# Last refinement of a feed-forward stage, block by block, with weights in homes of their own

**Profiler page.** The page is one execution under the profiler, slowest core; times in us unless marked ns, Lnnn a source line. Parts: engine busy times, 40 slices in busy tenths (PEclk is TensorE's granted clock), DMA queues, the critical chain, the costliest instruction groups (busy, mean ns, idle before and its releaser), DMA issues.

```text
span 2272.0 us, 50893 instructions; the slowest of 8 cores (2257.1 to 2272.0 us)
## 1 busy us (share of the span) xinstructions
PE 1982.2 (87%) x17328; PEld 1183.1 (52%) x17328; DVE 1176.0 (52%) x1771; ACT 1744.6 (77%) x2158; POOL 242.1 (11%) x404
## 2 busy tenths in 40 slices
PE   4779989999999999999888976888989898988974
PEld 3556656566565656655333443364646455554632
DVE  4643333333434333344111766868686868676770
ACT  3569989999999999999999355767575766667551
POOL 2011020110201102010112320000000000000011
PEclk9999999999999999999999988999999999999997
DMA  7432030210303102010357661125454646453566
GB/s 176 136 45 53 11 64 11 34 51 12 69 7 48 40 8 60 7 44 11 45 94 67 191 231 48 29 93 175 120 186 116 203 123 195 112 177 102 177 172 162
DMA packets 158065, 210.40 MB, mean 93 GB/s; under 512 B 79792, under 2 KB 81840, under 8 KB 157824
## 3 DMA queue, kind: packets, MB, share of 16 engines
q1 hardware_dynamic: 105040, 156.57, 22.8%
q0 software_dynamic: 52784, 50.59, 13.3%
HBM read 202.36 MB, written 29.49 MB: 102 GB/s over the span
## 4 chain that ended last, share of the span: by engine, by line
PE 51%; ACT 24%; issue 12%; DVE 7%; DMA 2%; DVEq 2%; ACTq 1%; SPq 1%; POOLq 0%; POOL 0%
ACT Ab L671 20%; PE pf L1068 11%; PE pf L564 9%; PE pf L556 5%; PE pf L519 4%; PE pf L1223 4%; PE pf L1153 4%; PE pf L1158 3%; PE pf L534 3%; PE pf L1156 1%; PE pf L1154 1%; DMA ring<-s_fw 1%; PE pf L1150 1%; ACT T L1338 1%; DVE bst L695 1%
## 5 line engine op out<-in xcount | busy, mean ns | idle before, releaser
L671 ACT ACTIVATE Ab<-pf,nshift 128x1024 bf16<-128x1024 f32 x1024 | 1060.3, 1124 | 50.9 <-PE pf L564 21.1
L564 PE MATMUL pf<-Ab,Vp 64*128 64x512 bf16 x4096 | 640.0, 377 | 5.1 <-DVE Ssum L754 0.6
L556 PE MATMUL pf<-Qp,Kp 64*128 64x512 bf16 x2048 | 403.8, 378 | 58.8 <-ACT Ab L671 53.4
L1338 ACT ACTIVATE T<-pf 128x512 f32<-128x512 f32 x480 | 262.5, 598 | 97.5 <-PE pf L1158 76.0
L564 PEld LDWEIGHTS pf<-Ab,Vp 64*128 64x128 bf16 x4096 | 240.4, 93 | 112.7 <-issue 97.3
L556 PEld LDWEIGHTS pf<-Qp,Kp 64*128 64x128 bf16 x2048 | 123.2, 93 | 268.4 <-issue 216.1
L519 PE MATMUL pf<-XnT,wkq 64*128 64x256 bf16 x3072 | 234.5, 271 | 17.4 <-ACT XnT L648 7.5
L519 PEld LDWEIGHTS pf<-XnT,wkq 64*128 64x128 bf16 x3072 | 167.0, 94 | 76.6 <-issue 30.1
L534 PE MATMUL pf<-wv,XnT 64*128 64x256 bf16 x2048 | 159.6, 280 | 2.4 <-PE pf L534 2.1
L1153 PE MATMUL pf<-CW,HL 128*128 128x512 bf16 x480 | 139.4, 401 | 19.3 <-ACT T L1338 18.2
L725 DVE TENSOR_SCALAR Kp<-pf,qkvb_pp 128x512 bf16<-128x512 f32 x64 | 48.0, 749 | 168.3 <-PE pf L519 168.2
(11 more groups left out here) (236 smaller groups left out, 2630.8 us busy)
## 6 DMA issues: line engine op xcount, KB each, us to landing
ring<-s_fw SPq DMA_DIRECT2D x368, 256.0 KB, 4.9
xt<-xb SPq DMA_DIRECT2D x32, 512.0 KB, 4.9
f2f<-fw POOLq DMA_DIRECT2D x32, 256.0 KB, 3.2
rb<-s_rc SPq DMA_DIRECT2D x64, 128.0 KB, 2.9
hx<-xb SPq DMA_DIRECT2D x16, 512.0 KB, 5.7
out<-hx SPq DMA_DIRECT2D x16, 512.0 KB, 4.1
XI<-out SPq DMA_DIRECT2D x16, 512.0 KB, 5.9
XB<-out POOLq DMA_DIRECT2D x16, 512.0 KB, 4.0
```

The costliest lines, as they stand in the source:

```text
L556: mm = t.matmul(bank(2 * (p % 2) + a), Kp[j % 2][64 * a:64 * a + 64, kt * 128:(kt + 1) * 128], Qp[j % 2][64 * a:64 * a + 64, qb * 512:(qb ...
L564: mm = t.matmul(bank(4 + a), Vpw[64 * r:64 * r + 64, j % 4, kt, 64 * a:64 * a + 128], Abuf[p % 4][64 * r:64 * r + 64, a * 512:(a + 1) * 51 ...
L671: a.activation(out=Abuf[p % 4], in_=bank(2 * (p % 2), 2), func=AF.Exp, scale=0.125, bias=nshift[:, p // 32:p // 32 + 1]).then_inc(sem["a_e ...
L1338: a.activation(out=TS[slot][:, hf * 512:(hf + 1) * 512], in_=bank(n % 4), func=func) \
```

**Old kernel.**

| | before |
|---|---|
| time, median of 3 (us) | 2272.18 (2271.16 to 2272.53) |
| profiled execution: time, span of its slowest core (us) | 2273.68, 2272.0 |
| span of the eight cores (us) | 2257.1 to 2272.0 |
| granted TensorE clock, mean of a core | 0.962 to 0.967 |
| busy: PE, ACT, DVE (share of the span) | 87%, 77%, 52% |
| chain that ended last: PE, ACT, issue, DVE, DMA | 51%, 24%, 12%, 7%, 2% |
| ring loads (256 KB each) | 368 |

**Task.**

```python
for _ in range(2):                       # two iterations
    ctx = concat([integrated, v])
    shared_ctrl = gelu(ctx @ shared_w1 + shared_b1) @ shared_w2 + shared_b2
    ctrl = experts(ctx_e, flat_idx, expert_w1, expert_b1, expert_w2, expert_b2)
    ...                                  # sigmoid, softplus, weights of two experts
    halt = sigmoid(gelu(integrated @ halt_w1 + halt_b1) @ halt_w2 + halt_b2)
    integrated = integrated + halt * (x_next - integrated)
    v = v + halt * (v_next - v)
refined = gelu(integrated @ refine_w1 + refine_b1) @ refine_w2 + refine_b2
out = xf + integration_weight * refined
# outside: x = x + layernorm(out)
```

**Modification.** In the last group (LAST = 7) the second refinement layer of the former group runs for both blocks from one load of its 16 pieces, in banks 4 to 7, spread over the rounds 2 to 9 of part D; both its sums stand in the second iteration of block 1. Group 7's own 32 pieces each get a home: buffers that nothing reads any more at that time, and for the last eight the ring's own. SyncE issues these loads between the former group's pieces. The refinement of group 7 runs block by block: E of block 0 in sixteen tiles of 128 columns, F of block 0, E of block 1, F of block 1. The transposes of block 0's result stand in part D of block 1.

```diff
--- before.py
+++ after.py
@@ -974,8 +974,23 @@
     sems("d_xfT", "d_XI0", "d_XI1", "t_g", "a_g", "t_x", "v_x", "a_x", "v_oh", "v_ds", "a_w", "v_hm",
          "t_c", "a_c", "v_k", "v_st", "a_xi", "d_xb", "t_w", "v_f", "v_fs", "g_fs", "a_f",
          "d_out0", "d_out1", "v_one", "v_hc", "a_h")
+    sems("t_e", "a_e")
     for k in range(RING):
         sems("d_r%d" % k)
+    for k in range(8):
+        sems("d_l%d" % k)
+
+    LAST = NG - 1
+
+    def slots(x, n):
+        return [x[:, i * 1024:(i + 1) * 1024] for i in range(n)]
+
+    last_homes = (slots(xfT, 2) + slots(ew1b, 8) + slots(rw1b, 2) + slots(hw1b, 2) + slots(sw1b, 1) + slots(vT, 2)
+                  + [VB[0], VB[1], HL[0], HG[0]] + slots(MK, 2) + [HX]
+                  + [ring[:, (320 + i) % RING * 1024:(320 + i) % RING * 1024 + 1024] for i in range(8)])
+
+    def last_tile(f):
+        return pf[:, 2048 + 128 * f:2048 + 128 * f + 128]
 
 
 
@@ -1036,7 +1051,6 @@
             count_pass(g + 1, "h0", "v_x")
     count_pass(NG - 1, "j0", "a_x")
     count_pass(NG - 1, "j1", "a_x")
-    count_tiles(NG - 1, "E", range(16))
 
     def left(g, name):
         return pass_left[pass_no[g, name]]
@@ -1169,6 +1183,8 @@
                 if g >= 2 and 1 <= 6 * b + k < 9:
                     pieces_f(g - 2, 1, 2 * (6 * b + k - 1), 2)
 
+        spread_last = {2: (0, 2), 3: (2, 3), 4: (5, 3), 5: (8, 1), 6: (9, 1), 7: (10, 1), 8: (11, 2), 9: (13, 3)}
+
         def part_d(g, b):
             for k in range(9):
                 if b == 0 and k == 0:
@@ -1183,12 +1199,18 @@
                     route_turn(g + 1)
                 if b == 0 and k == 1:
                     halt(g, 1)
-                if g >= 1 and b == 0 and k >= 6:
+                if g == LAST and 9 * b + k in spread_last:
+                    pieces_both(*spread_last[9 * b + k])
+                if 1 <= g < LAST and b == 0 and k >= 6:
                     pieces_f(g - 1, 0, (0, 2, 5)[k - 6], (2, 3, 3)[k - 6])
-                if g >= 1 and b == 1 and k < 4:
+                if 1 <= g < LAST and b == 1 and k < 4:
                     pieces_f(g - 1, 0, 8 + 2 * k, 2)
                 if g + 1 < NG and b == 0 and k >= 5:
                     route_mask(g + 1, k - 5)
+                if g == LAST and b == 1 and k == 7:
+                    t.wait_ge(sem["v_f"], 2 * LAST)
+                    t.wait_ge(sem["v_k"], kop(LAST, 1, 0, "o"))
+                    flip(LAST, "j0", IB[0])
 
         def part_e(g):
             t.wait_ge(sem[left(g, "j0")[0]], left(g, "j0")[1])
@@ -1224,20 +1246,48 @@
                                   ring[:, base + hf * 512:base + hf * 512 + 512], start=False, stop=i == 15)
                 mm.then_inc(sem["t_w"], 1)
 
-        def last_pieces():
-            g = NG - 1
-            open_f(g, 0)
-            t.wait_ge(sem["a_c"], 60 * NG)
-            for hf in range(2):
-                t.matmul(bank(hf), row0, fb2_r[:, hf * 512:(hf + 1) * 512], start=True, stop=False)
-            for i in range(16):
-                r = 48 * g + 16 + i
+        def pieces_both(i0, n):
+            if i0 == 0:
+                t.wait_ge(sem["a_g"], tile_no[LAST - 1, "E", 15] + 1)
+                t.wait_ge(sem["a_g"], tile_no[LAST, "C", 1] + 1)
+                t.wait_ge(sem["v_f"], 2 * (LAST - 1))
+                for name in ("v1", "h1"):
+                    t.wait_ge(sem[left(LAST, name)[0]], left(LAST, name)[1])
+                for half in range(4):
+                    t.matmul(bank(4 + half), row0, fb2_r[:, half % 2 * 512:half % 2 * 512 + 512], start=True, stop=False)
+            for i in range(i0, i0 + n):
+                r = 48 * (LAST - 1) + 16 + i
                 t.wait_ge(sem["d_r%d" % (r % RING)], 16 * (r // RING + 1))
                 base = (r % RING) * 1024
                 for b in range(2):
                     for hf in range(2):
-                        mm = t.matmul(bank((4, 0)[b] + hf), hrTv[:, i, b * 128:(b + 1) * 128],
+                        mm = t.matmul(bank(4 + 2 * b + hf), hrTv[:, i, b * 128:(b + 1) * 128],
                                       ring[:, base + hf * 512:base + hf * 512 + 512], start=False, stop=i == 15)
+                mm.then_inc(sem["t_w"], 1)
+
+        def last_e(b):
+            t.wait_ge(sem[left(LAST, "j%d" % b)[0]], left(LAST, "j%d" % b)[1])
+            for f in range(16):
+                if b == 0 and f % 4 == 0:
+                    t.wait_ge(sem["d_l%d" % (f // 4)], 64)
+                for kc in range(8):
+                    mm = t.matmul(last_tile(f), last_homes[f][:, kc * 128:(kc + 1) * 128],
+                                  intTv[:, kc, b * 128:(b + 1) * 128], start=kc == 0, stop=kc == 7)
+                mm.then_inc(sem["t_e"], 1)
+
+        def last_f(b, i0, i1):
+            if i0 == 0:
+                if b == 0:
+                    t.wait_ge(sem["a_c"], 60 * NG)
+                for hf in range(2):
+                    t.matmul(bank(2 * b + hf), row0, fb2_r[:, hf * 512:(hf + 1) * 512], start=True, stop=False)
+            for i in range(i0, i1):
+                if b == 0 and i % 4 == 0:
+                    t.wait_ge(sem["d_l%d" % (4 + i // 4)], 64)
+                t.wait_ge(sem["a_e"], 16 * b + i + 1)
+                for hf in range(2):
+                    mm = t.matmul(bank(2 * b + hf), hrTv[:, i, b * 128:(b + 1) * 128],
+                                  last_homes[16 + i][:, hf * 512:(hf + 1) * 512], start=False, stop=i == 15)
                 mm.then_inc(sem["t_w"], 1)
 
         def flip_last(g):
@@ -1277,10 +1327,14 @@
             part_d(g, 1)
             if g + 1 < NG:
                 halt(g + 1, 0)
-        pieces_f(NG - 2, 1, 0, 16)
-        flip_last(NG - 1)
-        part_e(NG - 1)
-        last_pieces()
+        last_e(0)
+        last_f(0, 0, 12)
+        t.wait_ge(sem["a_e"], 16)
+        t.wait_ge(sem["v_k"], kop(LAST, 1, 1, "o"))
+        flip(LAST, "j1", IB[1])
+        last_f(0, 12, 16)
+        last_e(1)
+        last_f(1, 0, 16)
 
 
     def gelu(a, n, parts, dst, bias):
@@ -1375,6 +1429,8 @@
                     route_weight(g + 1)
                 if k == 2:
                     load_table(AF.Sigmoid)
+                if g == LAST and b == 1 and k == 7:
+                    turned(LAST, "j0", intTv, 0)
                 if g >= 2 and b == 0 and k in (4, 6):
                     finish(2 * (g - 2) + (k - 4) // 2)
                 if g + 1 < NG and b == 0 and k >= 5:
@@ -1426,10 +1482,16 @@
             if g + 1 < NG:
                 residual_in(g + 1, 0)
         load_table(AF.Gelu)
-        turned(NG - 1, "j0", intTv, 0)
-        turned(NG - 1, "j1", intTv, 1)
-        part_e(NG - 1)
-        for B in range(2 * NG - 4, 2 * NG):
+        for b in range(2):
+            for f in range(16):
+                a.wait_ge(sem["t_e"], 16 * b + f // 4 * 4 + 4)
+                a.activation(out=hrTv[:, f, b * 128:(b + 1) * 128], in_=last_tile(f), func=AF.Gelu,
+                             bias=fb1_pp[:, f:f + 1]).then_inc(sem["a_e"], 1)
+                if b == 1 and f in (3, 7):
+                    finish(2 * NG - 4 + f // 4)
+            if b == 0:
+                turned(LAST, "j1", intTv, 1)
+        for B in range(2 * NG - 2, 2 * NG):
             finish(B)
 
 
@@ -1519,7 +1581,7 @@
             if B >= 2:
                 v.wait_ge(sem["d_out%d" % (B % 2)], 16 * (B // 2))
             v.wait_ge(sem["d_xb"], 16 * (B + 1))
-            v.wait_ge(sem["t_w"], 16 * min(B + 1, 2 * NG - 1))
+            v.wait_ge(sem["t_w"], 16 * (B + 1 if B < 2 * LAST - 1 else B))
             v.scalar_tensor_tensor(FO[B % 2], XB, rs2[:, B:B + 1], ps, ALU.mult, ALU.add) \
                 .then_inc(sem["v_f"], 1)
 
@@ -1592,10 +1654,14 @@
 
             v.wait_ge(sem["v_k"], kop(g, 0, b, "x"))
             v.tensor_tensor(T[7], XI[b], mubc, ALU.subtract).then_inc(sem["v_k"], 1)
+            if b == 1 and g == LAST:
+                finish_sum(2 * (LAST - 1), bank(4, 2))
             v.wait_ge(sem["a_c"], 2 * r + 8)
             v.scalar_tensor_tensor(T[8], T[3], sw_ap, T[0], ALU.mult, ALU.mult).then_inc(sem["v_k"], 1)
             v.wait_ge(sem["a_c"], 2 * r + 10)
             v.scalar_tensor_tensor(M, T[3], sw_ap, M, ALU.mult, ALU.mult).then_inc(sem["v_k"], 1)
+            if b == 1 and g == LAST:
+                finish_sum(2 * (LAST - 1) + 1, bank(6, 2))
             v.wait_ge(sem["a_c"], 2 * r + 12)
             v.scalar_tensor_tensor(T[1], T[5], c1, T[1], ALU.mult, ALU.mult).then_inc(sem["v_k"], 1)
             v.wait_ge(sem["a_c"], 2 * r + 14)
@@ -1612,7 +1678,7 @@
             v.tensor_tensor(T[8], T[8], T[2], ALU.add).then_inc(sem["v_k"], 1)
             done("b2")
             v.tensor_tensor(M, M, T[5], ALU.add).then_inc(sem["v_k"], 1)
-            if b == 1 and g >= 1:
+            if b == 1 and 1 <= g < LAST:
                 finish_sum(2 * (g - 1), bank(4, 2))
             done("A2")
             v.tensor_tensor(T[8], T[8], T[7], ALU.mult).then_inc(sem["v_k"], 1)
@@ -1662,12 +1728,11 @@
```

(25 more changed lines are left out.)

**After the run.** Change in run time: -0.42%.

The changed kernel takes 0.9958 of the time before (95% interval 0.9942 to 0.9975), 9.5 us less of 2272.18, which is 2262.7 us. The ratios leave out executions in which the cores of one die showed a lower clock and took longer. The forecast of 2249 us, with a range of 2239 to 2260, stood for 23 us less: the direction was right, the size was not. The profiled execution took 2261.51 us; its slowest core, core 0, spans 2259.9 us.

A forecast was written before the change was run, and what follows sets the result against it. The prediction took the weight ring as the bound, 16.1 us on the chain. Last IB near 2207.5, block 14's sum at 2222.7 and 24.3 us more gave 2247 to 2249; it predicted 2249 us, range 2239 to 2260.

The forecast's parts named there:

- The kernel is bound there by the weight ring, 16.1 us of waits: Behind the last iteration, TensorE waits 5.33 us for former group's pieces and 10.74 us for the last group's second layer.
- 36 loads take some 29 us, so the waits go: Last group: refinement loads start some 50 us earlier; 9.4 MB at 323 GB/s, some 29 us; both waits go.
- its strongest way to a slower kernel: New loads crowd out former group's last pieces, TensorE stalls inside the iteration, layers run at half speed: 2279 us; slower 0.05.
- The last IB is 4.8 us later, for two sums and a reload: Block 1's second iteration: sums 5.9 us apart, 2.4 us hidden by vector operations; last IB from 2202.7 to near 2207.5.
- Block 1's layers follow the last IB, and from it to the end are some 40 us: Block 1: first layer starts near 2211.5, takes 8.4 us, then 1 us gelu, 7 us second layer: last product 2228.
- The end hangs on block 14's sum, which waits for block 12's output: Block 14's sum waits for block 12's output until 2222.7; 24.3 us from that sum, the end comes near 2247 to 2249.

**Why the prediction was wrong.**

The kernel became 0.42% faster, 9.5 us, where 23 us were forecast. **The main cause: the last second iteration, up to the last IB, became 19.3 us longer (46.8 to 66.1 us from its first product, medians of the cores), where the forecast allowed for 4.8 us.** What follows that IB became 28.6 us shorter (68.3 to 39.7 us), as forecast. So group 7's first layer began hardly earlier, at 55.2 us instead of 56.3. With nearly all of the home traffic taken away it began at 43.0 us.

The runs split the delay. Each row gives what an edit took off the last IB and off the start of block 0's first layer:

| part | last IB, us | first layer, us | shown by |
|---|---|---|---|
| the former group's last pieces stand behind home loads in SyncE's order | 6.6 | 5.7 | the same loads with the pieces first: 59.5 and 49.5 us, no wait of TensorE for DMA |
| the second sum waits for a residual that is reloaded among the home loads | 4.9 | 6.6 | a second residual buffer on top: 54.6 and 42.9 us |
| both blocks' products stand between the control rounds on TensorE | 4.4 | 4.3 | half of the products left out, with the pieces first: 55.1 and 45.2 us |
| left over of 19.3 | 3.4 | | argued only: one more sum on the chain (1.3 us), and the 2.0 us that it still waits with the second buffer |

The second and the third part were each measured on top of the first. No run has all three edits, so that they add is argued.

What the change did gain, 9.3 us, comes to 1.1 us from that earlier start, 4.2 us from there to the last product (33.8 to 29.6 us) and 4.0 us from the last product to the end (25.0 to 21.0 us). In the second stretch TensorE waited 2.5 to 4.4 us before, over the eight cores, and in the changed kernel it shows no idle time at all.

Step by step:

- *The kernel is bound there by the weight ring, 16.1 us of waits.* This reading was wrong. The 5.33 and 10.74 us were pieces of the chain of waits that were transfers in flight, and TensorE worked through most of them: it was busy for 4.43 and 7.85 us of them. Its own waits for the ring in the kernel before, 2197 to 2250 us (total, times, longest), were 4.1 us, and the first layer of group 7 (L1068) began at 2212.00 us:

```profile
PE pf L1239 <- DMA ring<-s_fw: 3.0, 1, 3.0
...
PE pf L1223 <- DMA ring<-s_fw: 0.9, 2, 0.5
PE pf L1068 <- DMA ring<-s_fw: 0.2, 1, 0.2
```

```profile
2212.00 8.89 PE L1068 MATMUL pf<-intT,ring 128*128 128x256 bf16 x80 [2.22 <-ACT intT L1312]
```

- *36 loads take some 29 us, so the waits go.* The loads of group 7 came in time: its products wait for none. The order was the failed step, a term that the sum put at nothing. The last piece of the former group could have been issued by 2166.8 us and was needed near 2181 us, where the products of the piece two before it had ended at 2180.0; it left at 2181.22 us behind home loads and landed at 2192.13 us, and TensorE waited 7.37 and 3.03 us for the last two. The prediction named this crowding as its strongest way to a slower kernel, and gave slower a chance of 0.05; it came, but only inside the iteration, not with both blocks' layers at the lower clock.
- *The last IB is 4.8 us later, for two sums and a reload.* The reload's wait was right in kind and mis-sized. From one sum to the next the forecast took 5.9 us, as before. Less 2.4 us of vector operations that is 3.5 us, so the 4.8 us hold 1.3 us besides, the length of a sum, though one of the two sums stood in that iteration before. From sum to sum it is 10.5 us once the pieces come first, of which VectorE waits 6.7 us for the reload, and 5.9 us with the homes cut to a sixteenth. Among home loads the reload took 8.34 us, with the homes cut 3.9 us. The Trainium skill, "DMA: Bandwidth & Descriptors", section "Issuing engines are not separate DMA queues", says that transfers started by SyncE and GpSimd run on the same 16 DMA engines and interleave; the two durations agree. The 4.4 us for the products between the rounds were no term of the sum at all: it put all that the change adds on VectorE. But VectorE's waits for ScalarE up to the last IB were 5.7 us before, 10.7 us with the pieces first and 6.5 us with half of the products left out besides, as ScalarE waited for rounds that stood behind products.
- *Block 1's layers follow the last IB, and from it to the end are some 40 us.* The number was right, 39.7 us, and in part by luck. The path was another: the last IB lay ready for 1.7 to 2.5 us while TensorE was still at block 0's second layer, so its end set nothing. What set the last product was when block 0's first layer began: from there it took 29.6 to 29.8 us, in the changed kernel and in each of the six experiments. The 128 products of a block's first layer took 7.15 us on the chain, where 8.4 were taken, and from block 14's sum to the end it took 25.3 us, where 24.3 were.
- *The end hangs on block 14's sum, which waits for block 12's output.* So the chain shows it (5.62 us of that store, then the sum). But this wait was worth only 2.3 us: with own buffers for the last two sums block 14's came 11.1 us earlier and the end 2.3 us, as block 15's sum then stood right behind the last product (0.1 us, 2.2 in the changed kernel), and that product came only 0.6 us earlier.

**What to carry to other kernels.**

When a change starts loads earlier, write down the queue's order around the one load that the running stage still needs: a load with 14 us to spare was 11 us late because bulk loads for a later stage were issued ahead of it, and the same loads in the other order made TensorE wait for none of them. In the chain of waits a DMA piece is a transfer, not a wait; here the engine's idle time was 4.1 us against 16.1 on the chain. Before a delay of one result is added to the end, look whether the next engine is free to take that result: here the last IB lay ready for 1.7 us or more, and the start of block 0's layers set the last product. Work that is moved into gaps of one engine has to be priced at every engine that the gaps feed, and the reload of a single buffer has to be priced among the transfers that run with it (8.34 us here, 3.9 us without them).

**What the runs showed of the hardware that was not expected.**

- The issue of a 256 KB load by SyncE took 0.32 to 0.5 us at the start of the stage and up to 5.08 us in the middle of it, so an in-order stream of loads also holds back what stands behind it before it is in a queue. The Trainium skill, "DMA: Bandwidth & Descriptors", section "Queues, rings and completion order", says that each DMA engine takes the descriptors of one ring in their order; the piece that was issued last of 28 landed 10.91 us after its issue, just behind the home load issued before it (2180.62 us, landed 10.9 us later), which agrees.
- After a wait of 7.37 us four products of 512 columns took 1.86 us instead of 1.02, and the granted clock of the windows 2180 to 2190 and 2190 to 2200 us was 0.63 and 0.69, against 1.00 in the one before: part of that time was at 1.2 GHz, the lower of the clock's two levels.
- On GpSimd a small operation behind the issue of block 14's store began 5.02 us late in the changed kernel and 4.40 us late before, with nothing in the profile that releases it. With own buffers for the last two sums one began 6.17 us late, behind a reload that was issued right after two stores. What holds it was not tried.
